# Which loads stand first: x and W on the two load queues at the start of a fused kernel

### What is the reference?

```python
h = einsum('bct,bcd->bdt', x, weights[condition])
z = einsum('bsd,od->bso', h, W) + b
u = einsum('bsd,edr->ebsr', h, A)
m = einsum('ebsr,ero,e->bso', u, B, p_scores)
gamma = minimum(0.5 * norm(z) / (norm(m) + 1e-6), 1.0)
out = x + z + gamma * m
```

### Which lines change?

The two queues are filled in another order. ScalarE's queue had chunks 0, 1 and 2 of W. It now has the first x tile, then chunks 0 and 1 of W. SyncE's queue had, behind the indices and the small table, both x tiles and chunk 3 of W. It now has the second x tile, then chunks 2 and 3 of W. All else stays in its place: A and the scores follow, and the loads of the bias, of B and of the next x tiles wait for chunk 3 of W as before.

```diff
@@ SyncE
-            for j in range(TILES):
-                load_x(0, 0, j)
-            sp.dma_start(w_raw[:, K - 1, :], w_t[(K - 1) * P:K * P, :]).then_inc(w_in[K - 1], 16)
+            load_x(0, 0, 1)
+            for k in range(K // 2, K):
+                sp.dma_start(w_raw[:, k, :], w_t[k * P:(k + 1) * P, :]).then_inc(w_in[k], 16)
@@ ScalarE
-            for k in range(K - 1):
+            act.dma_start(x_sb[0][0][:, :], x_rows[0:P, :]).then_inc(x_in[0][0], 16)
+            for k in range(K // 2):
                 load_w(k)
```

### Where does the old version spend its time?

One profiled execution on the slowest core, in us unless ns is written; L12 is line 12 of the kernel. 1 busy time (PEld: TensorE's weight loads), 2 busy tenths in 40 slices (PEclk: granted clock), 3 DMA queues, 4 the chain that ended last, 5 costly groups with the idle time before them and its releaser, 6 DMA issues.

```text
span 160.4 us, 4336 instructions
## 1 busy us (share of the span) xinstructions
PE 151.8 (95%) x1382; PEld 87.6 (55%) x1382; DVE 124.5 (78%) x306; ACT 114.6 (71%) x304; POOL 82.1 (51%) x124
## 2 busy tenths in 40 slices
PE   6999999999999999999999999999999999999930
PEld 2688888545646454555545454554546464554600
DVE  5878799997886959596886869596877869596674
ACT  3895896957777786968777786959777776867260
POOL 3516729467556281828365381818365572805330
PEclk9999999999999999999999999999999999999995
DMA  5966006125160615335260716233261607140213
GB/s 166 311 145 252 6 8 261 68 87 197 60 222 16 227 47 165 110 114 166 82 202 16 230 39 196 82 138 131 82 196 39 239 20 226 43 143 0 80 55 133
DMA packets 12299, 20.07 MB, mean 125 GB/s; under 512 B 1817, under 2 KB 3034, under 8 KB 12282
## 3 DMA queue, kind: packets, MB, share of 16 engines
q1 hardware_dynamic: 10746, 18.03, 32.6%
q0 software_dynamic: 960, 0.92, 2.5%
q10 hardware_dynamic: 576, 0.92, 1.7%
HBM read 11.21 MB, written 8.65 MB: 124 GB/s over the span
## 4 chain that ended last, share of the span: by engine, by line
PE 82%; DVE 12%; issue 3%; ACT 1%; DVEq 0%
PE z_ps L1170 8%; PE z_ps L1172 7%; PE z_ps L1164 7%; PE hz_ps L1172 7%; PE hz_ps L1170 7%; PE hz_ps L1164 7%; PE m_ps L1208 5%; PE hz_ps L1069 4%; PE hu_ps L1069 4%; PE m_ps L1210 4%; PE m_ps L1209 4%; PE hu_ps L1195 4%; PE hu_ps L1196 4%; PE hu_ps L1197 4%; DVE w_lo L863 2%
## 5 line engine op out<-in xcount | busy, mean ns | idle before, releaser
L484 POOL TENSOR_TENSOR resid<-z_sb,x_sb 128x512 f32<-128x512 f32 x32 | 40.9, 1293 | 53.2 <-DVE x_lo L910 44.3
L439 POOL DMA_INDIRECT mix<-mix_table,index_now x26 | 25.4, 977 | 6.2 <-issue 5.2
L615 ACT ACTIVATE z_squares<-z_sb 128x512 f32<-128x512 f32 x32 | 20.3, 635 | 9.9 <-DVE z_sb L922 7.9
L1170 PE MATMUL z_ps<-w_lo,ht_hi 128*128 128x512 f16 (+1 forms) x64 | 24.4, 381 | 0.0
L1164 PE MATMUL z_ps<-w_hi,ht_hi 128*128 128x512 f16 (+1 forms) x64 | 24.4, 381 | 0.0
L1172 PE MATMUL z_ps<-w_hi,ht_lo 128*128 128x512 f16 (+1 forms) x64 | 24.4, 381 | 0.0
L964 DVE SCALAR_TENSOR_TENSOR out_sb<-m_ps,gam,resid 128x512 f32<-128x512 f32 x31 | 23.1, 747 | 0.0
L1164 PE MATMUL hz_ps<-w_hi,ht_hi 128*128 128x512 f16 (+1 forms) x60 | 22.8, 380 | 0.0
L1170 PE MATMUL hz_ps<-w_lo,ht_hi 128*128 128x512 f16 (+1 forms) x60 | 22.8, 380 | 0.0
L1172 PE MATMUL hz_ps<-w_hi,ht_lo 128*128 128x512 f16 (+1 forms) x60 | 22.8, 380 | 0.0
L609 ACT ACTIVATE x_hi<-x_sb,r_now 128x512 f16<-128x512 f32 x26 | 18.6, 716 | 5.7 <-DVE r_now L887 5.7
(11 more groups left out here) (164 smaller groups left out, 312.9 us busy)
## 6 DMA issues: line engine op xcount, KB each, us to landing
x_sb<-in_x SPq DMA_DIRECT2D x32, 256.0 KB, 2.9
out<-out_sb SPq DMA_DIRECT2D x31, 256.0 KB, 2.0
w_raw<-in_w_t ACTq DMA_DIRECT2D x3, 256.0 KB, 3.5
mix<-mix_table,index_now POOLq DMA_INDIRECT x26, 2.4
w_raw<-in_w_t SPq DMA_DIRECT2D x1, 256.0 KB, 5.4
a_raw<-in_a_t SPq DMA_DIRECT2D x1, 256.0 KB, 5.6
bias_all<-in_bias SPq DMA_DIRECT2D x1, 256.0 KB, 4.7
b_raw<-in_b_lora SPq DMA_DIRECT2D x1, 256.0 KB, 4.9
```

The costliest lines, as they stand in the source:

```text
L439: nc.gpsimd.indirect_dma_start(out=mix16[par][j][:, :, :, :].rearrange("p h n c -> p (h n c)"), out_offset=None, in_=table16, in_offset=ba ...
L484: nc.gpsimd.tensor_tensor(resid[par][j][:, :], z_sb[j][:, :], x_sb[q][j][:, :], ALU.add)\
L615: nc.scalar.activation(z_squares[j][:, :], z_sb[j][:, :], ACT.Square, accum_out=sumsq[:, 0, j:j + 1]).then_inc(z_squared[j], 1)
L1170: nc.tensor.matmul(z_ps[j], h_hi[:, k, rows_j], wt_lo[:, k, :], start=False, stop=False)
```

### How fast was the old version?

| | before |
|---|---|
| time, median of 3 | 162.1 us (162.05 to 164.74) |
| the profiled execution | 162.21 us, span 160.4 us |
| TensorE busy | 151.8 us (95%) |
| VectorE busy | 124.5 us (78%) |
| ScalarE busy | 114.6 us (71%) |
| chain that ended last | PE 82%, DVE 12%, issue 3%, ACT 1% |

### What happened to the run time?

Change in run time: +0.58%.

The changed kernel takes 163.14 us, the kernel before 162.23 us (medians of 21 runs each). The ratio is 1.0058, with a 95% interval of 1.0037 to 1.0079: slower by 0.9 us. Ratios leave out executions that ran in a slower state, so a ratio need not be the quotient of the medians beside it.

What follows compares the result with a forecast made beforehand. The prediction took the chain to be mostly TensorE from the first product of z to the end, so a late ht_hi adds its wait: 162.1 + 0.9 = 163.0 us, range 162.1 to 163.6.

Steps and rivals of the forecast that it cites:

- The place in the queue: ScalarE's load queue: W chunk 1 takes third place, held before by chunk 2, whose load landed at 7.14 us.
- The work behind the landing: ScalarE before ht_hi: cast (0.50 us) and squares (0.63 us) of chunk 1 move ht_hi's start from 7.73 to 8.86 us.
- when TensorE came free: TensorE before the first product of z: free at 8.59 us, so with ht_hi ending at about 9.45 it waits some 0.9 us.
- x brought early gained nothing: First mixing on TensorE: starts at 6.27 us behind the selection matmuls, x is there in time already, so earlier x gains nothing.
- the sum: Whole kernel: 162.1 us plus the 0.9 us wait of TensorE gives 163.0 us.
- The delay stays: After the first product: chain mostly TensorE, only one 0.4 us wait after 16 us, so its delay stays in the total.

### Why was the prediction right?

**The outcome.** The forecast was 163.0 us, slower by 0.9 us; measured were 163.14 us against 162.23 us, ratio 1.0058 (1.0037 to 1.0079). The main cause is the one forecast: with x at the head of ScalarE's queue, chunk 1 of W stands third there and lands late, and ScalarE must cast and square it before it may make the first `ht_hi`, for which TensorE waits 0.8 us. With only the squares of chunk 1 moved behind that point, and all loads as in the changed kernel, the time was 162.51 us against 162.45 us before, ratio 1.0007 (0.9985 to 1.0030). The same move in the kernel before gave 0.9982 (0.9942 to 1.0022), and brought `ht_hi` no earlier there.

**Which part of the change.** The x tile at the head of the queue, alone, gave the whole loss: ratio 1.0055 (1.0029 to 1.0082). There chunk 2 stood fourth on the queue and landed near 8.4 us, so in that kernel's trace its landing set `ht_hi` as much as the squares did. Chunk 2 moved to SyncE's queue, alone, gave 0.9990 (0.9959 to 1.0021).

**The place in the queue.** I took it that the load in third place lands when the third one had landed before, at 7.14 us. In the changed kernel chunk 1 was there at 6.60 us, with the squares moved at 6.78 us, and with x alone at the head at 7.15 us. The step held as to the place and was up to 0.5 us off as to the time. The DMA engines were busy for 0.91 or more of their time in each stretch between 2 and 7 us in the changed kernel, so a load brought forward takes its time from others. The Trainium skill, page "DMA: Bandwidth & Descriptors", section "Queues, rings and completion order", says that each DMA engine serves the queues that have work for it in turn, and takes up what one ring holds in order. The order within the queue agrees with 4.56 and 6.60 us for the loads in second and third place here; that the queues are served in turn no run here shows by itself.

**The work behind the landing.** I summed 1.13 us for the cast and squares of chunk 1, on top of the cast of chunk 2. Measured from start to start, from the cast of chunk 1 to that of chunk 2, it was 1.15 us (6.60 to 7.75). This term was right.

**The step that missed: when TensorE came free.** I read from the chain that TensorE came free at 8.59 us before the change. As `ht_hi` was ready at 8.32 us then (7.73 + 0.59), this gave TensorE 0.27 us in which a late `ht_hi` costs nothing. That slack was not there. The timeline has the first product at 8.37 us, 0.05 us behind the end of `ht_hi`; in the changed kernel it started 0.06 us behind it (8.83 to 8.89 us). The delay of `ht_hi` passed on one to one: 0.53 us, and the product 0.52 us later.

**x brought early gained nothing.** I said so because the first x tile was there in time, and did not look at the second. The second landed 5.3 us after its issue at 2.0 us before, near 7.3 us, and 3.6 us after 1.6 us, near 5.2 us, in the changed kernel. Before, its weight loads started at 7.42 us and TensorE booked no wait for it. Where only chunk 2 was moved, TensorE did wait:

```profile
PEld hu_ps L1050 <- DMA x_sb<-in_x: 0.3, 1, 0.3
```

That wait was hidden too, as `ht_hi` came later still. The forecast held, though its reason covered one tile of two.

TensorE was nevertheless free 0.5 us earlier in the changed kernel's trace (second mixing from 7.02 us, before from 7.53), and this is not the work of x. 0.2 us of it is the start of the first mixing (6.05 against 6.25 us), behind the small table, which ScalarE could use at 3.86 us instead of 4.07. The rest is the speed of TensorE. The first mixing took 1.44 us before and 1.13 us in the changed kernel, for the same eight matmuls. With the squares moved in the kernel before, it took 1.97 us, and the durations of its weight loads (ns, min/median/max) were nearly double those of the second mixing:

```profile
L1049 PEld LDWEIGHTS hz_ps<-mix,x_sb x8: 288/333/338, 5.9 to 7.4; 128*128 128x128 f32 x8
...
L1049 PEld LDWEIGHTS hu_ps<-mix,x_sb x8: 187/192/192, 7.7 to 8.4; 128*128 128x128 f32 x8
```

A matmul ahead of the mixing, which reads no x, shows the same. Here it is in the kernel before, in the changed one, and in the changed one with the squares moved:

```profile
5.75 0.52 PE L1107 MATMUL hz_ps<-warm 128*128 128x384 bf16 x1
```

```profile
5.55 0.45 PE L1108 MATMUL hz_ps<-warm 128*128 128x384 bf16 x1
```

```profile
5.18 0.32 PE L1108 MATMUL hz_ps<-warm 128*128 128x384 bf16 x1
```

TensorE went from about half to full speed at different moments of these executions. The granted clock reads 1.00 over this stretch in every trace, so the level is read from the durations here and not from the clock. Why the moment differs is open. It did not carry the loss: in the changed kernel TensorE was free at 8.08 us (7.02 + 1.06) and waited for `ht_hi` all the same.

**Why the sum still came out.** Part of it is luck. In the profiled execution `ht_hi` started at 8.26 us and not at 8.86, because chunk 1 landed early, and the span grew by 0.5 us. The median grew by 0.9 us. An estimate can be made of the median executions: time and span differ by 1.8 us in the traces (162.21 and 160.4 us), the first product starts 152.0 us before the span's end, and `ht_hi` starts 0.6 us before the product (table below). So 163.14 us puts the product near 9.3 us and `ht_hi` near 8.7 us, and 162.23 us puts the product near 8.4 us. With the 1.66 us from the landing of chunk 1 to `ht_hi` in the changed kernel's trace (6.60 to 8.26), chunk 1 landed near 7.0 us. By this estimate `ht_hi` was late by 0.9 us and not by the 1.13 forecast, and none of it was hidden, where 0.27 was to be. The two errors cancelled. The timed runs have no trace to show it.

**The delay stays.** The forecast that nothing behind the first product would give the time back held. In all six traces the span ended 152.0 to 152.1 us after the first product started:

| kernel | `ht_hi` starts | first product starts | span |
|---|---|---|---|
| before | 7.73 us | 8.37 us | 160.4 us |
| changed, squares of chunk 1 later | 7.83 us | 8.46 us | 160.5 us |
| before, squares of chunk 1 later | 7.95 us | 8.59 us | 160.7 us |
| changed | 8.26 us | 8.89 us | 160.9 us |
| before, chunk 2 on SyncE's queue | 8.52 us | 9.15 us | 161.2 us |
| before, x at the head of ScalarE's queue | 8.92 us | 9.55 us | 161.6 us |

### What carries over to other kernels?

When two queues keep the DMA engines busy, bringing one load to the head of a queue puts back those behind it: here chunk 1 of W went from 4.7 us (3.5 us after its issue at 1.2 us) to 6.6 us. Ask not only when the first consumer of the moved load starts, but what the consumer of each load put back has still to do, in its program order, before the critical path goes on. If a load must come late, first take the work that nobody waits for (here the squares) out from behind it: that took the loss back to 1.0007.

Read from the timeline, and not from the chain, when an instruction started: the chain had the first product 0.22 us too late, and the slack read from it did not exist.

### What did the runs show of the hardware?

The landing of a load varies by half a microsecond from trace to trace. The third load of 256 KB on ScalarE's queue was awaited until 7.14 and 7.43 us in the two kernels with W alone there, whose loads are the same, and until 6.60 and 6.78 us in the two with the queues of the change; with x alone at the head it was 7.15 us. A kernel whose critical path hangs on such a landing takes on that spread.

TensorE worked at about half speed at first and reached full speed at a moment that differed from trace to trace: the first mixing took 1.13 us in four of the six traces, 1.44 us in one and 1.97 us in one. A weight load of 333 ns among others of 192 is this, and not a wait for its data.

One profiled execution is a poor measure of half a microsecond. That of the kernel with chunk 2 moved alone showed an `ht_hi` at 8.52 us, later than the 8.26 us of the changed kernel, and took 162.99 us, while its median of 162.43 us was that of the kernel before.
